# Quantised layer: two of six gate-by-up products computed by GpSimd from ScalarE's copies, and GpSimd's weight splits of the first two experts placed behind the rounding

## What was changed

Pieces 1 and 4 are no longer multiplied by VectorE. ScalarE copies their scaled up product from PSUM to a fourth buffer `up_s` (one buffer for both pieces), and GpSimd multiplies it with the SiLU into `h`. VectorE still takes all six maxima, in the order 0, 2, 1, 3, 5, 4. GpSimd's splits of the first two experts' weights stand behind its share of the rounding. Three semaphores of the row transposes are merged into one that counts on (the lines that only rename it are left out of the diff).

```diff
@@ -182,6 +182,7 @@
         h = sb("h", [P, 3, TOK])
         wcl = h[:, :, :].rearrange("p c t -> p (c t)")[:, 0:2 * len(FC) * P + FI]
         th = ffn_room.rearrange("p (n t) -> p n t", n=4)
+        up_s = th[:, 3, :]
         dtmp = sb("dtmp", [P, 2, TPB, P])
         x2 = sb("x2", [P, NT, P])
...
@@ -290,6 +291,7 @@
         qs_ready = {k: sem(f"qs_{k}") for k in "xh"}
         QUANT_STEP = {"x": 1, "h": 2}
         th_pool = sem("th_pool")
+        up_taken, h_pool = sem("up_taken"), sem("h_pool")
         tq_ready, scales_ready, qT_psum, qT_ready = (
             sem(n) for n in ("tq_ready", "scales_ready", "qT_psum", "qT_ready"))
         gu_ready, sil_ready, h_ready, th_ready, hq_ready, down_ready, x2_ready = (
...
@@ -329,6 +331,9 @@
         OWN = (SMALL, SMALL, PROJ, PROJ)
 
         TH_DVE, TH_ACT, TH_POOL = (1,), (0, 3, 4), (2, 5)
+        H_POOL = (1, 4)
+        H_DVE = tuple(n for n in range(6) if n not in H_POOL)
+        H_ORDER = (0, 2, 1, 3, 5, 4)
         HQ_ORDER = (1, 0, 2, 3, 4, 5)
         SLOTS, SLOT_COLS = bank[7], bank[5]
         YT, W_ORDER = bank[7][:, 0:CAP], (0, 2, 1, 3)
...
@@ -482,12 +487,12 @@
             for b in range(NB - 1):
                 pool_normalise("f", b, x1)
 
-            pool.wait_ge(qT_ready, 2)
-            for e in range(2):
-                pool.wait_ge(w12_in[e % WR], 16 * (e // WR + 1))
-                pool.tensor_scalar(whl[:, e, 0, :], w12[:, e, :], 1.0, 0.0, ALU.mult, ALU.add).then_inc(wh_pool, 1)
-                pool.wait_ge(wh_pool, e + 1)
-                pool.tensor_tensor(whl[:, e, 1, :], w12[:, e, :], whl32[:, e, 0, :], ALU.subtract).then_inc(wl_pool, 1)
+            for k, n in enumerate(H_POOL):
+                c, m, half = n % 3, FC[n % 3][1], n // 3
+                pool.wait_ge(up_taken, k + 1)
+                pool.wait_ge(sil_ready, n + 1)
+                pool.tensor_tensor(h[0:m, c, half * HALF:(half + 1) * HALF], up_s[0:m, :], sil[0:m, n % 3, :],
+                                   ALU.mult).then_inc(h_pool, 1)
 
             pool.wait_ge(qs_ready["h"], 1)
             for n in TH_POOL:
...
@@ -505,6 +510,12 @@
 
             pool.wait_ge(gates_ready, 1)
             link(pool.tensor_scalar(tgb[:, :], sm[:, C_BQV:C_BQV + P], tg[:, 1:2], 0.0, ALU.mult, ALU.add))
+            for e in range(2):
+                pool.wait_ge(w12_in[e % WR], 16 * (e // WR + 1))
+                pool.tensor_scalar(whl[:, e, 0, :], w12[:, e, :], 1.0, 0.0, ALU.mult, ALU.add).then_inc(wh_pool, 1)
+                pool.wait_ge(wh_pool, e + 1)
+                pool.tensor_tensor(whl[:, e, 1, :], w12[:, e, :], whl32[:, e, 0, :], ALU.subtract).then_inc(wl_pool, 1)
+
             for i in range(NT):
                 pool.wait_ge(x2_ready, i // TPB + 1)
                 pool.tensor_tensor(xb[:, i, :], x2[:, i, :], tgb[:, :], ALU.add).then_inc(xb_ready, 1)
...
@@ -683,13 +694,27 @@
             act.activation(tqx[:, 0, :], bank[0][:, :], ACT.Identity, bias=magic_col, scale=qinv["x"][:, 0:1])\
                 .then_inc(tq_ready, 1)
             act.wait_ge(scales_ready, 1)
+
+            def take_up(n):
+
+                m = FC[n % 3][1]
+                act.wait_ge(gu_ready, 2 * n + 2)
+                if n != H_POOL[0]:
+                    act.wait_ge(h_pool, H_POOL.index(n))
+                act.activation(up_s[0:m, :], bank[3 + 2 * (n % 3)][0:m, :], ACT.Copy,
+                               scale=sgu[0:m, 3 + n % 3:4 + n % 3]).then_inc(up_taken, 1)
+
             for n in range(6):
                 m = FC[n % 3][1]
                 act.wait_ge(gu_ready, 2 * n + 1)
-                if n >= 3:
-                    act.wait_ge(h_ready, n - 2)
+                if n - 3 in H_POOL:
+                    act.wait_ge(h_pool, H_POOL.index(n - 3) + 1)
+                elif n >= 3:
+                    act.wait_ge(h_ready, H_DVE.index(n - 3) + 1)
                 act.activation(sil[0:m, n % 3, :], bank[2 + 2 * (n % 3)][0:m, :], ACT.Silu,
                                scale=sgu[0:m, n % 3:n % 3 + 1]).then_inc(sil_ready, 1)
+                if n - 1 in H_POOL:
+                    take_up(n - 1)
             act.preload_act_table_set(LOG_EXP)
             act.wait_ge(qs_ready["h"], 1)
             for n in TH_ACT:
...
@@ -960,8 +985,10 @@
             for n in range(6):
                 c, m, half = n % 3, FC[n % 3][1], n // 3
                 pe.wait_ge(qT_ready, half + 1)
-                if n >= 3:
-                    pe.wait_ge(h_ready, n - 2)
+                if n - 3 in H_POOL:
+                    pe.wait_ge(up_taken, H_POOL.index(n - 3) + 1)
+                elif n >= 3:
+                    pe.wait_ge(h_ready, H_DVE.index(n - 3) + 1)
                 rhs = qT[:, half * HALF:(half + 1) * HALF]
                 pe.matmul(bank[2 + 2 * (n % 3)][0:m, :], wguT[:, c, 0:m], rhs, start=True, stop=True)\
                     .then_inc(gu_ready, 1)
...
@@ -1037,7 +1064,8 @@
                                     wc[:, :], start=True, stop=True)
                 ins.then_inc(logits_psum, 1)
 
-            pe.wait_ge(h_ready, 6)
+            pe.wait_ge(h_ready, len(H_DVE))
+            pe.wait_ge(up_taken, len(H_POOL))
             pe.wait_ge(wgs_ready, 1)
             keep_clock(7, 0)
             turn_rows_c(0)
...
@@ -1461,19 +1489,35 @@
             dve.tensor_scalar(qT[:, HALF:TOK], hu[:, 1, :], -QMAX - 1, None, ALU.max).then_inc(qT_ready, 1)
             link(dve.memset(am["h"][:, :], 0.0))
             dve.wait_ge(scales_ready, 1)
-            for n in range(7):
-                if n < 6:
-                    c, m, half = n % 3, FC[n % 3][1], n // 3
-                    dve.wait_ge(gu_ready, 2 * n + 2)
-                    dve.wait_ge(sil_ready, n + 1)
-                    dve.scalar_tensor_tensor(h[0:m, c, half * HALF:(half + 1) * HALF], bank[3 + 2 * (n % 3)][0:m, :],
-                                             sgu[0:m, 3 + c:4 + c], sil[0:m, n % 3, :], ALU.mult, ALU.mult)\
-                        .then_inc(h_ready, 1)
-                if n:
-                    c, m, half = (n - 1) % 3, FC[(n - 1) % 3][1], (n - 1) // 3
-                    dve.wait_ge(h_ready, n)
-                    ins = dve.tensor_reduce(am["h"][0:m, n - 1:n], h[0:m, c, half * HALF:(half + 1) * HALF], X,
-                                            ALU.max, apply_absolute_value=True)
+            def hidden(n):
+
+                c, m, half = n % 3, FC[n % 3][1], n // 3
+                dve.wait_ge(gu_ready, 2 * n + 2)
+                dve.wait_ge(sil_ready, n + 1)
+                dve.scalar_tensor_tensor(h[0:m, c, half * HALF:(half + 1) * HALF], bank[3 + 2 * (n % 3)][0:m, :],
+                                         sgu[0:m, 3 + c:4 + c], sil[0:m, n % 3, :], ALU.mult, ALU.mult)\
+                    .then_inc(h_ready, 1)
+
+            def largest_h(n):
+
+                c, m, half = n % 3, FC[n % 3][1], n // 3
+                if n in H_POOL:
+                    dve.wait_ge(h_pool, H_POOL.index(n) + 1)
+                else:
+                    dve.wait_ge(h_ready, H_DVE.index(n) + 1)
+                return dve.tensor_reduce(am["h"][0:m, n:n + 1], h[0:m, c, half * HALF:(half + 1) * HALF], X,
+                                         ALU.max, apply_absolute_value=True)
+
+            hidden(H_DVE[0])
+            largest_h(0)
+            hidden(H_DVE[1])
+            largest_h(2)
+            hidden(H_DVE[2])
+            largest_h(1)
+            largest_h(3)
+            hidden(H_DVE[3])
+            largest_h(5)
+            ins = largest_h(4)
             link(ins)
             quant_scale("h", 6, 1)
             dve.wait_ge(qs_ready["h"], 1)
```

More of the change, by code:

```diff
@@ L279, in build @@
             sem(n) for n in ("scolT_ready", "scol_ready", "ks0_ready", "ks_ready", "ksT_psum", "ksT_ready"))
-        zT_psum = {k: sem(f"zTp_{k}") for k in "acn"}
+        zT_psum, TURNED = sem("zT_psum"), {"a": 0, "c": NB, "n": 2 * NB}
         zT_ready = {k: sem(f"zTr_{k}") for k in "acn"}
@@ L742, in _ @@
                     tiles = slice((b - 2) * TPB, (b - 1) * TPB)
-                    act.wait_ge(zT_psum["n"], b - 1)
+                    act.wait_ge(zT_psum, TURNED["n"] + b - 1)
                     act.activation(zT["n"][:, tiles, :].rearrange("p t m -> p (t m)"), bank[5][:, 0:TPB * P], ACT.Copy)\
@@ L871, in turn_rows_a @@
                 transposes(lambda t: ROWS_A[:, t * P:(t + 1) * P],
-                           lambda t: z["a"][:, b * TPB + t, :], TPB).then_inc(zT_psum["a"], 1)
+                           lambda t: z["a"][:, b * TPB + t, :], TPB).then_inc(zT_psum, 1)
             def turn_keys(b):
@@ L986, in turn_rows_c @@
                 transposes(lambda t: bank[ENC_BANK[b]][:, t * P:(t + 1) * P], lambda t: z["c"][:, b * TPB + t, :], TPB)\
-                    .then_inc(zT_psum["c"], 1)
+                    .then_inc(zT_psum, 1)
             def own_part(b):
@@ L1004, in turn_rows_n @@
                 transposes(lambda t: bank[5][:, t * P:(t + 1) * P], lambda t: x3[:, b * TPB + t, :], TPB)\
```

(6 more changed lines are left out.)

## The computation

```python
def _L0_ffn_ref(x, clip_x, clip_down, w_gate, w_up, w_down):
    def _act_fake_quant(x, clip_factor):
        scale = jax.nn.sigmoid(clip_factor) * jnp.max(jnp.abs(x)) / QMAX
        return jnp.clip(_ste_round(x / scale), -QMAX - 1.0, QMAX) * scale
    ...
    xq = _act_fake_quant(x, clip_x[0])
    gate = jnp.einsum('bsh,ih->bsi', xq, _weight_fake_quant(w_gate))
    up = jnp.einsum('bsh,ih->bsi', xq, _weight_fake_quant(w_up))
    h = _act_fake_quant(jax.nn.silu(gate) * up, clip_down[0])
    return jnp.einsum('bsi,hi->bsh', h, _weight_fake_quant(w_down))

x = x + jnp.tanh(g_xattn[0]) * _L0_xattn_ref(_layernorm(x, axis=-1), ctx_1024, ctx_1024, L0_xattn_scale_factor, L0_xattn_dropout_p)
x = x + jnp.tanh(g_ffn[0]) * _L0_ffn_ref(_layernorm(x, axis=-1), L0_ffn_clip_x, L0_ffn_clip_down, L0_ffn_w_gate, L0_ffn_w_up, L0_ffn_w_down)
x = x + jnp.tanh(g_xattn[1]) * _L1_xattn_ref(_layernorm(x, axis=-1), ctx_1024, L1_xattn_w_sim, L1_xattn_b_sim, L1_xattn_W_qv, L1_xattn_b_qv)
x = x + jnp.tanh(g_ffn[1]) * _L1_ffn_ref(_layernorm(x, axis=-1), L1_ffn_ln_gamma, L1_ffn_ln_beta, L1_ffn_Wr, L1_ffn_W12, L1_ffn_W3)
```

## Baseline

| what | value |
|---|---|
| median of 3 runs | 187.48 us (186.34 to 188.14) |
| the profiled execution's own time | 186.05 us |
| span of the profiled execution | 184.3 us |
| VectorE busy in the span | 133.1 us (72%) |
| ScalarE busy | 88.9 us (48%) |
| GpSimd busy | 84.6 us (46%) |
| TensorE matmul busy | 153.1 us (83%) |
| chain that ended last | PE 52%, VectorE 25%, issue 7%, DMA 5%, ScalarE 5%, GpSimd 3% |

### Profiler output for the unedited kernel

The page is one execution under the profiler, slowest core; times in us unless marked ns, Lnnn a source line. Parts: engine busy times, 40 slices in busy tenths (PEclk is TensorE's granted clock), DMA queues, the critical chain, the costliest instruction groups (busy, mean ns, idle before and its releaser), DMA issues.

```text
span 184.3 us, 2971 instructions
## 1 busy us (share of the span) xinstructions
PE 153.1 (83%) x899; PEld 121.5 (66%) x899; DVE 133.1 (72%) x477; ACT 88.9 (48%) x229; POOL 84.6 (46%) x110
## 2 busy tenths in 40 slices
PE   0589699746459888989999888999999999999970
PEld 0336486622156655867888767799898797898860
DVE  3756876577978998828667999958488786664362
ACT  4334566365723225653662532334566776685210
POOL 2180672604924310101334324058858888867423
PEclk9999999995756999999999999999999999999996
DMA  4999990000330000000012210003343662233844
GB/s 106 301 311 359 359 311 9 2 0 0 114 114 0 7 0 0 0 0 7 25 57 59 60 28 0 0 20 55 41 133 36 158 150 25 22 28 32 141 114 114
DMA packets 17086, 15.19 MB, mean 82 GB/s; under 512 B 1868, under 2 KB 14688, under 8 KB 16944
## 3 DMA queue, kind: packets, MB, share of 16 engines
q1 hardware_dynamic: 14208, 13.31, 23.5%
q0 software_dynamic: 2864, 1.71, 7.9%
HBM read 12.03 MB, written 3.21 MB: 83 GB/s over the span
## 4 chain that ended last, share of the span: by engine, by line
PE 52%; DVE 25%; issue 7%; DMA 5%; ACT 5%; POOL 3%; POOLq 0%; SPq 0%; DVEq 0%; ACTq 0%
PE bank L883 6%; PE bank L1238 6%; PE bank L854 5%; PE bank L1202 4%; PE bank L1208 4%; PE bank L1203 4%; PE bank L907 3%; PE bank L1096 3%; POOL both_rows L580 3%; PE bank L860 3%; PE bank L1153 3%; DMA both_rows<-x,idx_s 2%; DVE h L1469 2%; DVE oh L1694 2%; PE bank L1215 2%
## 5 line engine op out<-in xcount | busy, mean ns | idle before, releaser
L580 POOL DMA_INDIRECT both_rows<-x,idx_s x14 | 22.4, 1599 | 4.7 <-issue 4.0
L1816 DVE TENSOR_TENSOR room<-bank,probsT 128x320 f32<-128x320 f32 x32 | 15.5, 489 | 12.1 <-ACT probsT L822 11.9
L1202 PE MATMUL bank<-xhl,whl 128*128 128x320 f32 x64 | 22.0, 352 | 1.0 <-ACT xhl L777 0.7
L822 ACT ACTIVATE probsT<-bank 128x320 f32<-128x320 f32 x32 | 13.9, 438 | 17.2 <-PE bank L1208 17.2
L1203 PE MATMUL bank<-xhl,whl 128*128 128x320 f32 x64 | 19.2, 308 | 0.0
L860 PE MATMUL bank<-c 128*128 128x256 f32 x56 | 15.9, 434 | 0.0
L559 POOL DMA_INDIRECT keys<-z_rows,idx_g x11 | 11.3, 1024 | 9.8 <-DVE ws L1728 6.8
L1208 PE MATMUL bank<-xhl,whl 128*128 128x320 f32 x64 | 14.5, 311 | 0.0
L1202 PEld LDWEIGHTS bank<-xhl,whl 128*128 128x128 f32 x64 | 12.0, 188 | 2.7 <-ACT xhl L777 1.0
L860 PEld LDWEIGHTS bank<-c 128*128 128x128 f32 x56 | 11.5, 216 | 1.6
L1203 PEld LDWEIGHTS bank<-xhl,whl 128*128 128x128 f32 x64 | 12.1, 188 | 0.4
(11 more groups left out here) (287 smaller groups left out, 393.5 us busy)
## 6 DMA issues: line engine op xcount, KB each, us to landing
w<-w_T SPq DMA_DIRECT2D x8, 512.0 KB, 3.6
w<-w_T SPq DMA_DIRECT2D x8, 256.0 KB, 8.3
keysT<-ctx_T SPq DMA_DIRECT2D x1, 1024.0 KB, 7.2
keys<-ctx_keys SPq DMA_DIRECT2D x1, 768.0 KB, 6.8
both_rows<-zero SPq DMA_DIRECT2D x8, 64.0 KB, 6.3
both_rows<-x_wt SPq DMA_DIRECT2D x4, 128.0 KB, 1.8
z_rows<-z_a SPq DMA_DIRECT2D x4, 128.0 KB, 2.0
tqc<-both_rows SPq DMA_DIRECT2D x1, 512.0 KB, 4.6
```

The lines of the kernel that those rows point to most:

```text
L580: pool.indirect_dma_start(both_rows, bass.IndirectOffsetOnAxis(ap=idx, axis=0), rows, None, bounds_check=2 * TOK - 1, oob_is_err=False, co ...
L822: act.activation(silu[:, n % 2, :], bank[2 * (n % 2)][:, 0:CAP], ACT.Silu).then_inc(silu_e, 1)
L1202: pe.matmul(dst, whl[:, e % 2, 0, cols], xhl[:, e % 2, 0, :], start=True, stop=False)
L1816: dve.tensor_tensor(he[:, e % 2, c, :], bank[2 * (n % 2) + 1][:, 0:CAP], silu[:, n % 2, :], ALU.mult)\
```

## Expected

VectorE was taken to bound the kernel where the change acts; its removed 1.5 us become waiting and the moved splits cost nothing, so the sum is 0.0 us and the forecast 187.4 us, range 186.1 to 189.2.

## Measured

The edit cost 2.6% of the run time.

The kernel after takes 191.38 us (median of 4, 190.79 to 191.97), before 186.91 us (median of 4, 186.21 to 188.14) beside it: the ratio is 1.0255, with a 95% interval of 1.0215 to 1.0294. The change makes the kernel 4.5 us slower. Ratios in this document leave out disturbed executions, so that some differ a little from the quotient of the medians.

What follows compares the result with a forecast made beforehand.

Steps and rivals of the forecast that it cites:

- The splits' new place: Splits, 6.8 us, move behind 59.1 us and end near 66; GpSimd work behind them has slack; booked 0.0 us.
- The strongest way to slower: Splits beside VectorE's residual, statistics and normalisation: losing 0.3 of 6.8 us gives 189.5 us; slower by over 1%: chance 0.19.
- The product stage: First product to last maximum: VectorE's removed 1.5 us become waiting in a serial chain; end 52.4 us, as before.

## Review

### Why the prediction was wrong

*The splits' new place was counted as free.* This is the step that failed. The prediction asked whether GpSimd's own later work had slack there, which it had (the sums of its bias adds are first read near 90 us), and booked 0.0 us; it did not ask, in its sum, what VectorE does beside the splits. The term booked at nothing measured 4.0 us in this stage and 0.8 us behind it. At the old place, from 43.8 to 50.7 us, VectorE made products with one operand in PSUM and maxima of one operand, and these had the same 0.74 to 0.75 and 0.67 to 0.69 us with the splits beside them and without. At the new place, from 58.9 to 66 us, it adds two SBUF tiles and multiplies small SBUF columns, in a chain that everything behind waits for, and each of these that starts while a split runs waits for its end: adds of 0.42 us became 0.75 and 1.35 us, a multiply of 0.16 became 2.20. **That is the main cause: with the splits alone moved and all products left on VectorE the kernel took 191.42 us, as slow as with the whole change (191.38), and with the products moved and no splits it took 187.23 us, the time of the kernel before (187.18).**

The Trainium skill, "SBUF — State Buffer", section "Who interferes with whom", says: "A DVE instruction with two SBUF inputs contends with a GpSimd instruction that reads SBUF", not with one that only writes it. The traces agree: the adds of 0.75 and 1.35 us took 0.42 and 0.43 with GpSimd fills of 1024 columns, which write and read nothing, in the splits' place. The section also has VectorE's two-port modes, which tensor_scalar can enter when its operands meet the conditions, contend with GpSimd in general. The trace fits that: beside these fills two normalisations, which are tensor_scalar, ended 0.08 us after the end of a fill, and one pair took 1.32 us where 0.60 is its own length. That they run in such a mode no run here shows.

*The risk was named, and mis-sized.* The strongest way to slower was that VectorE loses 0.3 of the 6.8 us of splits, 2.0 us, to 189.5 us; the range ended below that, at 189.2. The direction and the partner were right; the share was too small. VectorE lost 3.98 us: 3.3 beside the splits, and most of the rest beside GpSimd's bias adds, which now stand behind the splits and so beside the normalisations. The row behind the estimate was the rounding in the kernel before, where GpSimd took 0.96 us for 512 columns. In it GpSimd was slow, for a reason that no run here tests, and VectorE's instruction of 512 columns beside it took only 0.48 us. From such a row the loss of VectorE cannot be read.

*What follows a delay was left out.* TensorE stood idle for 4.0 us, came back at a granted clock of 0.67 from 67 to 71 us, and 0.80 us more were lost until VectorE's first reduction over a row that TensorE has turned. The sum had no term for this. In the kernel with the splits alone moved the clock was 0.51 there, and 1.62 us were lost between the same two places; with no splits it was 1.00 and nothing was lost. That the clock makes all of this difference was not tried by itself. The sum for the kernel after is -0.3 + 4.0 + 0.8 = 4.5 us, as much as the medians differ (191.38 - 186.91 = 4.47). That it fits so well is partly luck: it is taken from two executions whose spans differ by 5.8 us (190.1 and 184.3). The 1.3 us between come near 110 us, where TensorE had a granted clock of 0.50 instead of 1.00 and needed 5.82 us for 18 products instead of 4.13. With the splits alone moved the clock was 1.00 there, so whether this fall belongs to the change stays open.

*The product stage was right.* The two products took 1.5 us of VectorE's time, and this time was to become waiting in a serial chain of copies and GpSimd products, with the last maximum's end near 52.4 us, as before. It ended at 52.05: GpSimd's product took 1.27 us (1.2 forecast), the SiLUs and the copy followed each other at 0.6 us where up to 0.68 was assumed. Of 1.5 us taken from VectorE, which bounds this stage, 0.3 came out of it, and the kernel with the products moved and no splits shows nothing of that: its ratio to before is 1.0024 (0.9974 to 1.0075).

### What to carry to other kernels

Before GpSimd work is moved, list what VectorE does at the new place: here instructions with two SBUF operands waited for the end of a GpSimd instruction that reads SBUF, even those of two columns, while products with a PSUM operand, maxima and statistics (0.49 us for two of them beside a split, as without one) ran on, and normalisations waited for mere fills too. Long GpSimd work belongs beside such VectorE stages, or where VectorE idles. Moving work off the engine that bounds a stage gives only what the new chain of handovers leaves: lay out that chain with durations first.

### What the runs showed of the hardware

The wait depends on the partner's instruction and not on one's own size: a 128x2 multiply took 2.20 us, ending 0.01 us after GpSimd's 1024-column subtraction. Cutting GpSimd's splits has its own price: 16 pieces of 256 columns took 9.5 us where the four whole ones took 7.0, and a subtraction of 256 columns took 0.72 us where one of 1024 took 2.36. GpSimd fills of 1024 columns, which read nothing, left two-operand adds at 0.42 and 0.43 us but stretched a normalisation pair from 0.60 to 1.32.
